# Three transformer layers and a rotation: the openings of all layers in orders of their own, with the row maxima of head groups 0 and 1 beside the products of the last two batches

**Trace summary.** How to read it: one execution, slowest core, us unless ns; L and a number is a source line. 1 busy time by engine, 2 the same in 40 slices (tenths; PEclk the granted TensorE clock), 3 DMA queues, 4 the chain that set the end, 5 groups by cost and what they waited for, 6 DMA issues and landing times.

```text
span 1595.9 us, 26748 instructions
## 1 busy us (share of the span) xinstructions
PE 1459.5 (91%) x8965; PEld 1000.3 (63%) x8965; DVE 1208.7 (76%) x2412; ACT 933.7 (59%) x1690; POOL 745.0 (47%) x1651
## 2 busy tenths in 40 slices
PE   5889999887999999897789998899898999989998
PEld 4653334666899988785543334788785333468885
DVE  7569998756798677656589997677866999875643
ACT  4428887443666654574358887444643888754432
POOL 0556650255475543025655667676765666630000
PEclk9988999988999999998779999999998999999999
DMA  6575541024945544426644531201056454100001
GB/s 174 149 225 117 143 104 25 16 46 95 267 136 157 156 135 117 131 79 186 197 118 126 144 74 5 47 4 20 4 153 200 99 141 106 23 1 1 1 1 60
DMA packets 105061, 158.91 MB, mean 100 GB/s; under 512 B 35028, under 2 KB 71878, under 8 KB 104792
## 3 DMA queue, kind: packets, MB, share of 16 engines
q1 hardware_dynamic: 98396, 142.36, 29.7%
q0 software_dynamic: 6528, 14.85, 8.5%
HBM read 113.45 MB, written 39.10 MB: 96 GB/s over the span
## 4 chain that ended last, share of the span: by engine, by line
PE 65%; DVE 20%; ACT 4%; issue 3%; DMA 3%; SPq 2%; POOL 1%; DVEq 0%; ACTq 0%; POOLq 0%
PE psum L1484 19%; PE psum L1644 11%; PE psum L1635 9%; PE psum L1609 8%; PE psum L1894 6%; PE psum L2031 5%; DVE minus_max L2352 2%; DVE bn L2275 2%; PE psum L1541 1%; DVE minus_max L2357 1%; DVE x_norm L2297 1%; PE psum L1776 1%; DMA raw_a<-in_L_cond_b 1%; DVE hid_lo L2807 1%; ACT x_mod L1311 1%
## 5 line engine op out<-in xcount | busy, mean ns | idle before, releaser
L1382 ACT ACTIVATE probs<-psum 128x512 f32<-128x512 f32 x768 | 401.9, 601 | 106.6 <-PE psum L1635 106.3
L1609 PE MATMUL psum<-k_stack,q_stack 54*128 54x512 f32 x768 | 253.9, 476 | 24.2 <-DVE minus_max L2352 17.4
L2352 DVE TENSOR_REDUCE minus_max<-psum 128x2 fp32r<-128x1024 f32 x195 | 237.7, 1219 | 27.8 <-PE psum L1609 27.3
L1484 PE MATMUL psum<-x_split,w_hi 128*128 128x512 f32 (+1 forms) x684 | 244.8, 401 | 11.7 <-DVE x_tail L2314 4.6
L1635 PE MATMUL psum<-q_stack,k_stack 55*128 55x512 f32 x768 | 250.3, 462 | 0.4 <-ACT probs L1382 0.4
L2357 DVE TENSOR_REDUCE minus_max<-psum 128x1 fp32r<-128x512 f32 x378 | 242.0, 683 | 5.4 <-PE psum L1609 4.6
L1609 PEld LDWEIGHTS psum<-k_stack,q_stack 54*128 54x128 f32 x768 | 121.5, 197 | 149.3 <-DVE minus_max L2357 57.2
L981 POOL TENSOR_TENSOR qr_m<-qr_m 64x8 f32<-64x8 f32 (+35 forms) x544 | 194.2, 357 | 42.6
L1644 PE MATMUL psum<-probs,o_t 128*19 128x512 f32 x1536 | 206.0, 609 | 6.1 <-ACT o_t L1361 3.2
L1635 PEld LDWEIGHTS psum<-q_stack,k_stack 55*128 55x128 f32 x768 | 123.3, 194 | 125.5 <-ACT probs L1382 113.9
L976 POOL TENSOR_TENSOR qr_m<-qr_rows 64x288 f32<-64x288 f32 (+31 forms) x64 | 47.1, 736 | 242.7 <-DMA qr_rows<-qr_rows 242.7
(11 more groups left out here) (409 smaller groups left out, 3275.5 us busy)
## 6 DMA issues: line engine op xcount, KB each, us to landing
qk_parts_d<-qk_parts SPq DMA_DIRECT2D x48, 512.0 KB, 6.7
raw_b<-in_L_cond_w SPq DMA_DIRECT2D x36, 432.0 KB, 4.7
q_stack<-qk_parts_d SPq DMA_DIRECT2D x96, 144.0 KB
k_stack<-qk_parts_d SPq DMA_DIRECT2D x96, 144.0 KB
raw_a<-in_L_cond_w SPq DMA_DIRECT2D x36, 384.0 KB
q_stack<-qk_parts_d SPq DMA_DIRECT2D x96, 72.0 KB
k_stack<-qk_parts_d SPq DMA_DIRECT2D x96, 72.0 KB
moe_out_d<-branch SPq DMA_DIRECT2D x9, 576.0 KB, 3.2
```

The source lines that it names most:

```text
L1382: act.activation(PE_[:, v // 4, 2 * hf + pr, :], psum[:, score_bank(16 * i + v), :], ACT.Exp, scale=SCALE).then_inc(s_e, 1)
L1484: i = pe.matmul(dst, a, r, start=(n == 0), stop=(n == len(terms) - 1))
L1609: return pe.matmul(psum[:, bank, :], Q6[half(hf, STK), g, pr, P * qt:P * qt + P], K6[half(hf, STK), g, pr, :], start=True, stop=True)
L2352: dve.tensor_reduce(MX[:, i % 2, u:u + 9:8], psum[:, bank:bank + 2, :], AX.X, ALU.max, negate=True).then_inc(s_mx, 1)
```

**Starting point.**

| | before |
|---|---|
| time, median of 3 | 1603.79 us |
| the profiled execution | 1597.65 us, span 1595.9 us |
| TensorE busy | 1459.5 us (91%) |
| VectorE busy | 1208.7 us (76%) |
| ScalarE busy | 933.7 us (59%) |
| chain that ended last | PE 65%, DVE 20%, ACT 4%, issue 3%, DMA 3% |
| L2352, maxima of two tiles | 195 x 1219 ns |
| L2357, maximum of one tile | 378 x 683 ns |
| L2345, remainder of a q-k block | 60 x 687 ns |
| batch 3's last remainder until attention starts | 96.9 to 116.6, 798.2 to 817.9, 1213.1 to 1231.9 us |

**Computes.**

```python
mod = silu(c) @ w_adaln + b_adaln            # shift, scale, gate, twice
h = ln(x) * (1 + sc_msa) + sh_msa
q, k, v = split(h @ w_qkv + b_qkv)           # 16 heads of 18
attn = softmax((q @ k.T) * 18 ** -0.5)
x = x + g_msa * ((attn @ v) @ w_proj + b_proj)
h = ln(x) * (1 + sc_mlp) + sh_mlp
x = x + g_mlp * (moe(h) or gelu(h @ w1 + b1) @ w2 + b2)
# after layer 2: x = x + ((x @ U) @ expm(A) - x @ U) @ U.T,  U = qr(P), A skew from cond
```

**Change tried.** Each layer's opening becomes a list of its own for each engine. The q-k blocks and values of all batches are 36 slots (9 per batch), and the 32 score tiles of groups 0 and 1 are put behind them, two to a slot, from slot 19 (layers 0 and 1) or 16 (layer 2) on, in three banks of their own, with one reduction for each tile. The stacks of groups 0 and 1 are loaded as soon as batch 0's parts are stored, in halves between the stores of batches 1 and 2. The turns of the later batches go between the slots (`TURN_AT`), some in a second `x_norm` and `x_mod` buffer. In layer 1 the last expert tile and batch 1's combination come first, each later batch's before its statistics, and the split of the projection's weights moves from the end of the experts into batch 0's products; the statistics of layers 0 and 1 are cut in moments and root. The modulation of the next layer is made during group 0 of attention, and copied out in one instruction instead of four.

The core of the diff (the lists of ScalarE, of layer 0 on VectorE and of layers 0 and 2 on the queue are left out, as are the renamings):

```diff
-WEIGH_UNIT = {10 * HM + 6: 0, 10 * HM + 7: 1}
-TURN_UNIT = 10 * HM + 4
+WEIGH_UNIT = 10 * HM + 7
+TURN_UNIT = 10 * HM + 2
...
+TURN_AT = ({(0, 3): (1, (0,)), (0, 4): (1, (1,)), (0, 5): (1, (2,)), (1, 3): (2, (0,)), (1, 4): (2, (1,)), (1, 6): (2, (2,)),
+            (1, 8): (3, (0,)), (2, 0): (3, (1,)), (2, 1): (3, (2,))},
+           {(0, 6): (1, (0, 1)), (0, 7): (1, (2,)), (0, 8): (2, (0, 1)), (1, 3): (2, (2,)), (1, 6): (3, (0,)), (1, 7): (3, (1,)),
+            (2, 0): (3, (2,))},
+           {(1, 2): (3, (0, 1)), (1, 4): (3, (2,))})
+STACK_PARTS = ((0, 2), (0, 1, 2, 3), (1, 3), (1, 2, 3, 4))
...
         def maxima_done(l, i):
 
-            layer = 8 + 12 * (B * HG - 2) + 15
-            return layer * l + (layer if i == B * HG else 8 + 12 * (i - 1) if i else 0)
+            layer = 32 + 12 * (B * HG - 3) + 15
+            return layer * l + (layer if i == B * HG else 32 + 12 * (i - 2) if i >= 2 else 16 * i)
+
+        def first_bank(n):
+            return 2 + n % 3
+
+        def first_beside(l, b, m):
+
+            slot, begin = (QN + TT) * b + m, (19, 19, 16)[l]
+
+            def upto(s):
+                s = max(0, s - begin)
+                if l < 2:
+                    return min(32, 2 * s)
+                if s <= 2:
+                    return 2 * s
+                full, rest = divmod(s - 2, QN + TT)
+                return 4 + 14 * full + min(2 * rest, QN + rest)
+
+            return upto(slot), upto(slot + 1)
 
...
+                def first_half(g, hf):
+
+                    if hf == 0:
+                        for m in STACK_PARTS[g]:
+                            sp.wait_ge(s_pd[m], parts_in(l, 0))
+                        if g >= 2:
+                            sp.wait_ge(s_tr, 3 * tn(l, 0, B - 1) + 3)
+                    load_half(g, hf)
+
+                def first_stack(g):
+                    first_half(g, 0)
+                    first_half(g, 1)
...
+                def opening_1():
+
+                    store_parts(0, range(QN))
+                    next_ada(0)
+                    first_stack(0)
+                    first_stack(1)
+                    load_ones()
+                    store_parts(1, range(QN))
+                    next_ada(1)
+                    store_parts(2, range(QN))
+                    sp.wait_ge(s_cb, 2 * B)
+                    load_gate(1, 1)
...
+                (opening_0, opening_1, opening_2)[l]()
+                first_half(2, 0)
                 place_max(0)
-                load_stacks(3)
+                first_half(2, 1)
+                store_parts(B - 1, range(QN))
...
+                    if v == 10 and i == 0 and l + 1 < LAYERS:
+                        mod_rows(l + 1)
...
+            def first_scores(l, b, m):
+
+                for n in range(*first_beside(l, b, m)):
+                    g, k = divmod(n, 16)
+                    if n == 0:
+                        pe.wait_ge(s_fx, 3 * tn(l, 0, B - 1) + 3)
+                        pe.wait_ge(s_gr, rows_copied(0))
+                    if k == 0:
+                        pe.wait_ge(s_ld[g], LOAD * (B * l + 1))
+                    if n >= 3:
+                        pe.wait_ge(s_mx, maxima_done(l, 0) + n - 2)
+                    score_tile(g, k, first_bank(n)).then_inc(s_s, 1)
+
+            def opening(l):
+
+                if l == 0:
+                    first_mods()
+                    turn(0, 0, 0)
+                    first_gates()
+                for b in range(B):
+                    for m in range(QN + TT):
+                        if m < QN:
+                            qk(l, b, m)
+                        else:
+                            value(l, b, m - QN)
+                        if (b, m) in TURN_AT[l]:
+                            turn(l, 0, *TURN_AT[l][b, m])
+                        if l == 0 and (b, m) == (0, 6):
+                            turn_p()
+                        if l == 0 and (b, m) == (0, 8):
+                            mlp_mods()
+                        first_scores(l, b, m)
+                pe.wait_ge(s_r1, QN * B * (l + 1))
+                pe.wait_ge(s_v, NT * (l + 1))
...
+                def rows_of_next(k):
+                    if i == 0 and l + 1 < LAYERS:
+                        mod_rows(l + 1, k)
+
                 maxima(0, 2)
                 turned(0, 3)
                 maxima(2, 4)
+                rows_of_next(0)
                 previous(1)
                 turned(3, 4)
                 maxima(4, 6)
                 turned(4, 6)
+                rows_of_next(1)
                 maxima(6, 7)
                 previous(2)
                 turned(6, 7)
                 maxima(7, 9)
...
-                qkv(l, 2, last_turn)
-                qkv(l, 3, lambda n: early_scores(l, n - 1))
-                pe.wait_ge(s_r1, QN * B * (l + 1))
-                for k in range(16):
-                    scores(l, 1, k)
-                    if l + 1 < LAYERS and k == 3:
-                        mod_rows(l + 1)
-                pe.wait_ge(s_v, NT * (l + 1))
-                if l + 1 < LAYERS:
-                    pe.wait_ge(s_gr, rows_copied(l + 1))
+                opening(l)
                 for i in range(B * HG - 3):
...
+            def first_maxima(l, b, m):
+                for n in range(*first_beside(l, b, m)):
+                    g, k = divmod(n, 16)
+                    one_max(l, g, k // 2, k % 2, first_bank(n))
+                    if n == 15:
+                        turn_max(l, 0)
+
+            def opening_0():
...
+            def opening_1():
+
+                tile_take(TILES - 1)
+                combine_pair(1)
+                qk_rest(1, 0, (0,))
+                moments(1)
+                split_lo_qkv(1, 2)
+                qk_rest(1, 0, (1,))
+                rsqrt(1)
+                qk_rest(1, 0, (2,))
+                normalise(1, 0, 1)
+                qk_rest(1, 0, (3, 4))
+                split_lo(("p", 1), RAWP, WPH, WPL, WPT)
+                combine_pair(2)
+                stats(2)
+                normalise(1, 0, 2)
+                low(1, 0, 1)
+                combine_pair(3)
+                qk_rest(1, 1, (0,))
+                moments(3)
+                qk_rest(1, 1, (1,))
+                rsqrt(3)
+                normalise(1, 0, 3)
+                low(1, 0, 2)
+                qk_rest(1, 1, (2, 3, 4))
+                qk_rest(1, 2, (0,))
+                low(1, 0, 3)
+                for m in range(1, QN + TT):
+                    first_maxima(1, 2, m)
+                    if m < QN:
+                        qk_rest(1, 2, (m,))
+
+            def opening_2():
+
+                ffn_take(sets_of(1)[-1], B - 1)
+                qk_rest(2, 0, (0,))
+                ffn_scale(sets_of(1)[-1], B - 1)
+                qk_rest(2, 0, (1, 2))
+                ffn_sum(sets_of(1)[-1], B - 1)
+                moments(B - 1)
+                qk_rest(2, 0, (3,))
+                rsqrt(B - 1)
+                qk_rest(2, 0, (4,))
+                normalise(2, 0, B - 1)
+                qk_rest(2, 1, range(QN))
+                low(2, 0, B - 1)
+                for m in (7, 8):
+                    first_maxima(2, 1, m)
+                for m in range(QN + TT):
+                    first_maxima(2, 2, m)
+                    if m < QN:
+                        qk_rest(2, 2, (m,))
+
+            def last_batch(l):
+                for m in range(QN + TT):
+                    first_maxima(l, B - 1, m)
+                    if m < QN:
+                        qk_rest(l, B - 1, (m,))
...
-                    def third_batch(m):
-                        if 1 <= m <= 3:
-                            combine_pair(2, (m - 1,))
-                        if m == QN - 1:
-                            stats(2, l, 0)
-
-                    def fourth_batch(m):
-                        if m == 0:
-                            stats(3, l, 0)
-                            normalise(l, 0, 3)
-                        if m == QN - 1:
-                            low(l, 0, 3)
-
-                    def second_batch(m):
-                        if m == 0:
-                            stats(1, l, 0)
-                        if m == 2:
-                            normalise(l, 0, 1)
-
-                    qkv(l, 0, second_batch)
-                    low(l, 0, 1)
-                    qkv(l, 1, third_batch)
-                    normalise(l, 0, 2)
-                    combine_pair(3)
-                    low(l, 0, 2)
-                    qkv(l, 2, fourth_batch)
-                else:
-                    def last_batch(m):
-                        if m == 1:
-                            ffn_add(sets_of(l - 1)[-1], B - 1)
-                        if m == 3:
-                            stats(B - 1, l, 0)
-
-                    ffn_take(sets_of(l - 1)[-1], B - 1)
-                    qkv(l, 0, last_batch)
-                    qkv(l, 1, lambda m: normalise(l, 0, B - 1) if m == 0 else None)
-                    qkv(l, 2, lambda m: low(l, 0, B - 1) if m == 2 else None)
```

(98 more changed lines are left out.)

360 lines of the change are left out of this document (164 added, 196 removed).

**Effect.** Faster: a run takes 2.4% less time than it did.

| | before | after |
|---|---|---|
| time, median | 1604.03 us of 4 (1603.26 to 1605.03) | 1562.06 us of 4 (1560.94 to 1565.31) |
| ratio | | 0.9763, 95% interval 0.9731 to 0.9794 |
| the profiled execution | 1597.65 us, span 1595.9 us | 1562.74 us, span 1561.0 us |
| TensorE, VectorE, ScalarE busy | 1459.5, 1208.7, 933.7 us | 1442.1, 1211.6, 931.2 us |

The kernel is 42.0 us faster by the medians. The two profiled executions are 34.9 us apart, since that of before was 6.4 us under its median and that of after 0.7 us over. The quotient of the two medians is 0.974, inside the interval of the ratio on record.

The account below looks back on a forecast made before the run. It took VectorE alone to pace each opening's end, with TensorE's score tiles waiting; moving the reductions beside products and reordering gives 14 + 20 + 6 = 40 us off 1603.8, so 1563.5 us, expected 1547 to 1582 us.

Parts of the forecast that it names:

- the overlap that the forecast put first: Openings of all three layers: 32 row-maximum reductions move beside the last batches' products, in single tiles of about 0.65 us.
- the work does not vanish: Openings: score tiles add to TensorE's 13.3 us batch of products; a product slot needs TensorE 2.1 us, VectorE 2.0.
- three banks' coupling: Openings: product, score, maximum and remainder coupled through three banks cost some 3 us per layer; 32 tiles add 7.7 us.
- attention is untouched: Attention in each layer: both engines are nearly full there, so what the opening gives is kept.
- Layer 0, 14 us forecast: Layer 0's opening: batch 1's statistics go behind the first products' needs, group 1's stack comes earlier; 14 us in all.
- Layer 1, 20 us forecast: Layer 1's opening: last tile first, batch 2 combined earlier, stacks there when scores come; about 20 us.
- Layer 2, 5 to 7 us forecast: Layer 2, 1185.77 to 1231.9, 46 us, becomes about 5 + 2 x 13.3 + 8 + 3 less a turn; gives 5 to 7 us.
- a turn that it did not price: Layer 2's opening: the turn that moves forward, subtracted from the sum without a size of its own.
- The strongest counter-case: Stack loads come late; TensorE stands behind score tiles some 15 us per layer; near 1612 us; chance of slower 0.04.
- 40 was forecast: Sum over the three openings: 14 + 20 + 6 = 40 us off 1603.8.

Follow-up runs that it names:

- the run with one extra product: Kernel with late score tiles, plus one 128 x 512 product into an unused bank behind each of group 1's tiles: 1596.3 us, against 1579.9 with none.
- the fillers: Extra 128 x 512 products behind each of group 1's tiles in the late-score-tile kernel (1579.9 us): 1581.4 us with two, 1596.3 us with one.

**Why the prediction was right, and which of its steps were not.**

The kernel went from 1604.0 to 1562.1 us, and 1563.5 was forecast. The gain lies in the three openings, which took 14.4, 15.2 and 5.9 us less; the rest of the kernel is the same within 0.7 us in sum. The main cause is the new order of the openings: VectorE's lists, the places of the turns, the early loads, and the next layer's modulation moved into attention. With all of that kept and only the score tiles put back to where they stood before (head group 0's beside batch 3's products, group 1's behind the last product), the openings still gave 34.1 of 35.6 us (layer 0's alone varies by 2.8 us between traces), and the kernel took 1579.9 us: some 25 of the 42 us. The second cause is the overlap that the forecast put first, these 32 tiles and row maxima beside the products of the last two batches. It is worth the other 18 us or so by the medians, but hardly any of that in the openings (1.5 us in the traces): 13.7 us are in the three groups of attention behind each opening, and 5.1 us in stretches that the tiles don't touch, which stay unexplained.

- That the work does not vanish but moves under TensorE's products, at about 2.1 us a slot: right in kind. From the last q-k remainder to the start of attention it was 18.8 us in layer 2 and is 5.9 us, and a slot takes 2.26 us. With the maxima cut to 64 columns it took 2.27 us, and with the score tiles cut to 128 columns 2.08 us, so TensorE sets it, with VectorE's 2.0 us close behind.
- That a tile costs TensorE 0.24 us and three banks' coupling 3 us a layer: the sum held, the terms didn't. A slot without tiles takes 1.61 us and one with two tiles 2.26 us, so beside products a tile costs 0.32 us, because TensorE loses about 0.1 us each time that it changes between products and tiles. What was called coupling is this: 32 times 0.08 us is 2.6 us.
- That attention is untouched and keeps what the openings give: right in the sum. The modulation of the next layer now stands in group 0 of layers 0 and 1, which takes 11.3 and 11.8 us instead of 10.0, and group 1 is shorter in turn. Three groups together take 31.1, 31.5 and 31.9 us, where it was 31.5, 32.3 and 31.8; after that a group takes 10.05 us in both kernels.
- Layer 0, 14 us forecast, 14.4 measured. The reason given, statistics of batch 1 behind what the first products need, carries 4.4 to 7.1 us of it: with VectorE's old order there alone put back, attention started at 106.5 us, against 102.1 us in the changed kernel's trace and 99.3 us in one of the same layer on the same chip. What the rest is made of (ScalarE's order, batch 1's turn behind batch 0's products, early stacks) was not taken apart.
- Layer 1, 20 us forecast, 15.2 measured: the term that was mis-sized. TensorE still stands for 15.1 us, 13.1 of them in one wait ahead of batch 1's products, for batch 2's normalised rows. Halving the expert gathers gave 2.1 us there, and letting batch 1's products go first lost 2.6 us. For the last 10.3 of the 13.1 us VectorE works without a gap: its chain of combining, statistics and normalising for batch 2 holds on, and the forecast had counted it as shortened by a new order.
- Layer 2, 5 to 7 us forecast, 5.9 measured, but not by the overlap. The forecast's sum came to 42.6 of 46 us, and the 1.5 to 3.5 us more were put down to a turn that it did not price. With the tiles put back behind the products this opening took 65.3 us against 64.7. The overlap's gain was eaten here by tiles that came too early (TensorE stood 2.1 us for the stack's load) and alone in the value slots: with the first tile two slots later and two to a slot, the opening took 58.6 us. Of the 5.3 us that this layer gains without the overlap, 2.9 are there by the end of batch 1, whose last remainder comes 21.6 us after the MLP's last rows instead of 24.5. Batch 3's turn stands elsewhere among the products there; that this is the reason was not tested.
- What the forecast left out is how the granted clock and the moved modulation meet. With the tiles put back behind the products, TensorE's granted clock fell to 0.50 (1.2 GHz) while it ran single tiles behind VectorE's maxima, and the first group of attention in layers 0 and 1 took 16.1 us instead of 11.3 and 11.8; with extra products that kept the clock at 1.00 it took 11.1 us. The kernel before ran its group 0 at 0.50 as well, and took 10.0 us, since the modulation was not in it. So the overlap won nothing back from the clock that the kernel before had lost: it keeps the clock at 1.00 where the change put 24 more products, and this is what lets them stand there at no cost. "TensorE: Matmul & The Clock Gate" of the Trainium skill, in the section "Why this matters for your kernels", advises against long idle gaps of the engine between bursts of matmuls; here the clock fell without a long gap, in a stretch of short ones (8.2 us busy of 9.8).
- The strongest counter-case, stacks that come late with TensorE standing behind them, was the right one to fear. With those two loads of layers 0 and 1 moved back behind batch 2's stores, TensorE stood 27.2 us (9.4 and 17.8, where the forecast had 15 a layer) and the kernel took 1595.7 us. It didn't happen because the loads are issued right behind batch 0's stores; only layer 2 kept a wait, of 2.1 us.

The closeness of 1563.5 to 1562.1 is in part luck. By the traces the openings gave 35.5 us and the kernel 34.9 us, where 40 was forecast, with layer 1 counted 4.8 us too high; the medians are 42.0 us apart because they gave 7 us more than the two profiled executions did.

**What to carry to other kernels.**

Small work that one engine paces should be spread under another engine's long work; price it there by the pace of a slot, with the cost of changing between kinds of matmuls, and not by its bare length. An in-order engine must not meet the small work before its operands: late loads turned a gain of 42 us into 9, and starting two slots later shortened an opening by 5.6 us. Behind a stretch in which TensorE trickles along, look at its granted clock before work is moved there: a group of attention at 0.50 took 10.0 us without the moved products and 16.1 us with them. And put back the part of a change that seems to be the main one alone, before it is called the cause: here it was the smaller one.

**What the runs showed of the hardware.**

TensorE changes between the 54-row score tiles and the 128-row products at a price. In batch 3 of layer 2 of the changed kernel (timeline of TensorE), products follow each other at 0.23 to 0.24 us, and the first tile starts 0.33 us after the last product and the second product 0.33 us after the first:

```profile
1181.20 0.39 PE L1600 MATMUL psum<-x_split,wqkv_hi 128*128 128x512 f32 x1
1181.42 0.40 PE L1600 MATMUL psum<-x_tail,wqkv_tail 98*128 98x512 f32 x1
1181.75 0.50 PE L1749 MATMUL psum<-k_stack,q_stack 54*128 54x512 f32 x2
1182.19 0.50 PE L1600 MATMUL psum<-x_split,wqkv_hi 128*128 128x512 f32 x1
1182.52 0.39 PE L1600 MATMUL psum<-x_split,wqkv_lo 128*128 128x512 f32 x1
```

Where tiles and products alternate one by one, in the run with one extra product, each takes 0.43 us at the full clock:

```profile
85.84 0.50 PE L1747 MATMUL psum<-k_stack,q_stack 54*128 54x512 f32 x1
86.27 0.50 PE L1704 MATMUL psum<-wqkv_hi 128*128 128x512 f32 x1
86.70 0.49 PE L1747 MATMUL psum<-k_stack,q_stack 54*128 54x512 f32 x1
```

This is a large part of what the fillers cost. With two of them a tile and its two products took 1.09 us (87.85 to 88.94 us in that trace); three matmuls in a row at 0.23 us would be about 0.7 us, an estimate from the rows above, close to the 0.6 us that a tile took behind VectorE's maxima. "TensorEngine Tiling (Array Packing)" of the Trainium skill, section "Key Properties", says that a change of the tiling mode drains TensorE. The trace shows a loss of 0.1 us a change in the slots and of 0.2 us a matmul where every matmul is a change, which would fit; that such a drain is the reason, no run here shows.

TensorE's granted clock can stay at 0.50 through work that is nearly dense: for the 16 us of a group in which it was busy 15.5 us, and in group 0 of the kernel before, busy 4.00 and 3.48 of 4 us.

The other surprise was the spread: one kernel's executions on one chip differed by up to 20 us (the kernel before, 1585.8 to 1605.8 us of 17), and the clock fell in other places in stretches that no edit touched. In the profile of after the clock was 0.91 from 1366 to 1406 us, in layer 2's MLP, where it was 1.00 in the profile of before, and the stretch to the end, from layer 2's attention on, took 3.2 us longer. Whether the whole spread is the clock's was not tested.
